# Axial attention over eight images: two residual tile sets used in turn, and several small tiles folded into larger ones

## The chip, the cores and the metric

The kernel runs on one core of one Trainium2 chip. The time is the device time of one execution in microseconds (us), the median of a few runs. The core has five instruction queues that meet only in semaphores: TensorE (PE; its weight loads are listed apart as PEld), VectorE (DVE), ScalarE (ACT), GpSimd (POOL) and SyncE (SP). SyncE computes nothing and issues DMAs; ScalarE issues some too. All DMAs of the core are carried by the same 16 DMA engines.

## The reference

The input is x, 8 images of 512 channels, 128 rows and 128 columns, in float32. A 1x1 convolution makes q, k and v of 64 channels each; channels attend to channels, once for each column (contracting over rows) and once for each row (contracting over columns). Then a 1x1 convolution goes back to 512 channels and x is added.

```
qkv = einsum('bchw,oc->bohw', x, qkv_w) + qkv_b
q, k, v = split(qkv, 3, axis=1)
out_h = einsum('bwqk,bkhw->bqhw', softmax(einsum('bqhw,bkhw->bwqk', q, k)), v)
out_v = einsum('bhqk,bkhw->bqhw', softmax(einsum('bqhw,bkhw->bhqk', q, k)), v)
out = einsum('bchw,oc->bohw', gamma * (out_h + out_v), out_w) + out_b + x
```

## The kernel before

Each image is worked in two stages, and the projection of the image before runs beside them.

**Row stage**, 16 steps of 8 image rows. A step takes two chunks of x (1 MiB each, tiles `x1_0` and `x1_1`, called slots 0 and 1 below), and TensorE multiplies them with the qkv weights in four groups of 16 matmuls (`qkv`, L412): the first two groups read slot 0, the last two slot 1. VectorE adds the bias to q and k and writes them to `qk_t` (L763); ScalarE copies v to `v_t` (L618). TensorE transposes v (L460) and multiplies q with k for each row (`step`, L467); VectorE subtracts the row maximum into `es` (L777), ScalarE takes the exponential into `pr` (L634), GpSimd normalises it; ScalarE places the transposed probabilities on the diagonal of `bd` (L608), and TensorE multiplies with v (L433). GpSimd also copies `qk_t` into the big array `QK` (`copy_qk`, L280), which holds q and k of the whole image for the second stage.

**Column stage** (`middle`): QK is transposed in place, channel by channel (L525), and 16 groups of 8 columns go through the same attention in 8 turns, with `es`, `pr` and `pt`.

**Projection of the image before.** Its 16 steps have four units each, one for every 128 output channels. A unit is four matmuls (`project`, L397) into one pair of PSUM banks and one VectorE instruction (L732) that adds the bias and x. That x is loaded a second time, 512 KB per unit, into the residual tile `x2[o]`; the sum is written over it and stored from there. The next unit's matmuls wait until the sum has been read out of PSUM (L394).

The steps of a row stage go in rounds of four: in the first step of a round no projection runs (the quiet step below), in the other three one projection step each, so that 12 of the 16 lie in the row stage and 4 in the column stage. Image 0 has none beside it, and the projection of image 7 runs alone at the end (the tail).

**The queues.** ScalarE issues the loads of x1: slot 0 again after group 2 of a step has been read out, slot 1 after group 4 (L625), each for the next step. SyncE issues everything of x2 in program order (`load`, L210, and `step`, L215): it waits for the sum of unit o, stores it, then waits for the store of unit o-1 to end (L212) and loads unit o-1 of the next step into the same tile. On TensorE round 0 of an image is written out and rounds 1 to 3 are a loop over one body (L560); the images are a loop too (L572). In the tail x is loaded into sets of free tiles (`x_end`): x2, x1 and four in QK; after the four stores of a step SyncE loads the set that they free.

Of the kernel before, what the change touches and what calls it, by code (L numbers as in the profile page):

```python
# [12 lines left out]
D = C // 8  # L13
# [20 lines left out]
SETS = 6  # L34
# [4 lines left out]
def axial_attention(nc, x, wqkv_t, qkv_b, wo_t, out_b, gamma, out):  # L39
# [17 lines left out]
    with ExitStack() as ctx:  # L57
# [3 lines left out]
        def sem(name):  # L61
# [20 lines left out]
        x2 = [sb(f"x2_{o}", [P, ROWS * W]) for o in range(OC)]  # L82

        x_end = [[x2[o][:] for o in range(OC)],
                 [x1[o // 2][:].rearrange("p k n -> p (k n)")[:, o % 2 * ROWS * W:(o % 2 + 1) * ROWS * W]
                  for o in range(OC)]]
        x_end += [[QK[:].rearrange("p q r d -> p (q r d)")[:, (n * OC + o) * ROWS * W:(n * OC + o + 1) * ROWS * W]
                   for o in range(OC)] for n in range(SETS - 2)]
        qk_t = sb("qk_t", [P, 2, PAIRS, 2, D])
# [3 lines left out]
        v_t = sb("v_t", [P, PAIRS, 2, D])  # L93

        es = [sb(f"es{i}", [P, GPAIRS, D]) for i in range(2)]
# [4 lines left out]
        bd = sb("bd", [P, PAIRS, 2 * D])  # L100
        pt = [sb(f"pt{i}", [P, GW, D]) for i in range(2)]
        wo_raw = qk_t[:, 0, :, :, :].rearrange("p j a d -> p (j a d)")
# [23 lines left out]
        qk_stored = sem("qk_stored")  # L126
# [10 lines left out]
        pv_done = sem("pv_done")  # L137
        bd_ready = sem("bd_ready")
# [60 lines left out]
        def _(sp):  # L199
# [9 lines left out]

            def load(b, s, o, t):  # L210

                sp.wait_ge(stored[o], 16 * t + 1)  # L212
                sp.dma_start(x2[o][:], xo[b, o, :, bass.ds(s * (ROWS * W), ROWS * W)]).then_inc(x2_loaded[o], 16)

            def step(b, s, following):  # L215

                t = b * STEPS + s
                for o in range(OC):
                    sp.wait_ge(added, OC * t + o + 2)
                    sp.dma_start(yo[b, o, :, bass.ds(s * (ROWS * W), ROWS * W)], x2[o][:]).then_inc(stored[o], 16)  # L220
                    if o > 0:
                        load(*following, o - 1, t + 1)
                load(*following, OC - 1, t + 1)
# [10 lines left out]
            def load_end(s):  # L234
                for o in range(OC):
                    n = s % SETS
                    if s >= SETS:
                        sp.wait_ge(end_stored[n][o], stores(n, s // SETS))
                    sp.dma_start(x_end[n][o], xo[B - 1, o, :, s * ROWS * W:(s + 1) * ROWS * W])\
                      .then_inc(end_loaded[n][o], 16)  # L240

            sp.wait_ge(qkv_done, B * STEPS * PAIRS + 1)
            load_end(1)
            sp.wait_ge(eh_done, B * GROUPS + 1)
            for s in range(2, SETS):
                load_end(s)
            for s in range(STEPS):
# [4 lines left out]
                if s + SETS < STEPS:  # L252
                    load_end(s + SETS)
# [6 lines left out]
        def _(pool):  # L260
# [4 lines left out]
            opened(pool, qk_stored, late_kept, v_norm, h_norm, s_lo)  # L265


            qk_due, split_due = pool.alloc_register("qk_due"), pool.alloc_register("split_due")
            pool.reg_mov(qk_due, PAIRS + 1)
# [3 lines left out]

            def copy_qk(b, s):


                pool.wait_ge(qk_kept, qk_due)
                pool.reg_add(qk_due, qk_due, PAIRS)
                for q in range(2):
                    nc.gpsimd.tensor_copy(QK[:, q, bass.ds(s * ROWS, ROWS), :],  # L280
                                          qk_t[:, q].rearrange("p j a d -> p (j a) d")).then_inc(qk_stored, 1)
# [35 lines left out]
            def round_of_steps(b, r):  # L317
                for u in range(ROUND):
# [6 lines left out]
                    copy_qk(b, s)  # L325
# [12 lines left out]
            def image(b, second):  # L338
                if second:
                    pool.wait_ge(h_norm, b * GROUPS + 1)  # L340
                    low_parts(b - 1, 0, S, 0, qk_stored, 2 * b * STEPS + 1)
                    copy_qk(b, 0)
                    with pool.Fori(1, BESIDE) as s:
                        norm_rows(b, s - 1)
                        low_parts(b - 1, s, S, s, v_norm, b * STEPS + s + 1)
                        copy_qk(b, s)
# [30 lines left out]
        def _(pe):  # L377
# [129 lines left out]
            def middle(b, second):  # L507
                if not second:
                    pe.wait_ge(consts_ready, 4)
# [406 lines left out]
```

## Time and profile before

| | |
|---|---|
| median of 3 runs | 2947.73 us (2939.09 to 2958.58) |
| the profiled execution | 2949.89 us, of which 2948.0 us span |
| PE busy, PEld busy | 2646.6 us (90%), 2407.2 us (82%) |
| DVE, ACT, POOL busy | 1453.6 us (49%), 807.8 us (27%), 683.0 us (23%) |
| TensorE clock granted, mean | 0.969 of 2.4 GHz |
| DMA, whole span | 808.75 MB, mean 274 GB/s |
| SP's queue q1, ACT's queue q10 | 50.0% and 29.8% of the 16 DMA engines' time |

Busy time is the time in which an engine's instructions were under way; a wait is put down to what ended it. The row stage of image 1 runs from 284 to 553 us of the span, that of image 7 from 2427 to 2703, the tail from 2790 to the end.

### The profile page before, as it was taken

The page shows a single profiled execution, that of the slowest core. Times are in us where ns is not written, and L with a number is a line of the kernel's source. Part 1 is how long each engine was busy: PE and PEld are TensorE (multiplying, and loading weights), DVE is VectorE, ACT ScalarE, POOL GpSimd, SP SyncE. Part 2 cuts the span into 40 slices and gives each one's busy share as a digit, 9 for nine tenths or more (in the row PEclk, how much of TensorE's full clock was granted, in tenths as well). Part 3 has the DMA queues.
Part 4 walks back from the last instruction along what each step waited for, and adds up shares of the span by engine and source line. Part 5 has one row for each costly group of instructions (what it writes and reads, how often), then busy time and mean ns, then how long its engine had stood idle before and what let it go on. Part 6 is the DMA issues. An engine that isn't in the chain of part 4 may idle for free.

```text
span 2948.0 us, 63296 instructions
## 1 busy us (share of the span) xinstructions
PE 2646.6 (90%) x21504; PEld 2407.2 (82%) x21504; DVE 1453.6 (49%) x2436; ACT 807.8 (27%) x1921; POOL 683.0 (23%) x865
## 2 busy tenths in 40 slices
PE   8998999989999899998999989998999989999863
PEld 8997888878888788877888788887888878889642
DVE  2235444564446544474444744448444474445762
ACT  1224222332224322242222422224222242223410
POOL 1111222222222222222222212222222222222331
PEclk9999999999999999999999999999999999999986
DMA  6550889868998689976899778997788868897899
GB/s 190 161 171 15 301 301 306 275 227 289 315 311 278 224 298 313 303 265 235 301 311 315 261 238 303 307 310 254 242 301 304 294 230 272 299 313 245 310 396 389
DMA packets 284100, 808.75 MB, mean 274 GB/s; under 512 B 20992, under 2 KB 21632, under 8 KB 283904
## 3 DMA queue, kind: packets, MB, share of 16 engines
q1 hardware_dynamic: 148736, 537.66, 50.0%
q10 hardware_dynamic: 135168, 268.45, 29.8%
q8 instruction: 126, 2.06, 0.3%
q14 instruction: 70, 0.57, 0.1%
HBM read 537.59 MB, written 268.44 MB: 273 GB/s over the span
## 4 chain that ended last, share of the span: by engine, by line
PE 44%; DMA 30%; issue 13%; DVE 6%; POOL 2%; ACT 1%; SPq 1%; POOLq 0%; ACTq 0%; DVEq 0%
PE psum L412 29%; DMA out<-x 15%; DMA x<-x 13%; PE psum L397 8%; DVE x L732 3%; PE psum L433 2%; DMA out<-QK 2%; POOL pr L332 1%; PE psum L525 1%; PE psum L467 1%; POOL s_hl L307 1%; PE psum L503 1%; PE psum L460 1%; PE psum L423 1%; ACT s_hl L597 1%
## 5 line engine op out<-in xcount | busy, mean ns | idle before, releaser
L412 PE MATMUL psum<-wqkv,x 128*128 128x192 f32 x8192 | 1459.7, 334 | 96.9 <-DMA x<-x 66.2
L412 PEld LDWEIGHTS psum<-wqkv,x 128*128 128x128 f32 x8192 | 1380.2, 195 | 142.4 <-issue 99.7
L732 DVE SCALAR_TENSOR_TENSOR x<-psum,bias_o,x 128x1024 f32<-128x1024 f32 x472 | 605.4, 1284 | 278.2 <-PE psum L397 146.1
L763 DVE TENSOR_TENSOR qk_t<-psum,bias_qkv 128x256 f32<-128x256 f32 x512 | 217.1, 424 | 907.7 <-PE psum L412 907.3
L397 PE MATMUL psum<-s_hl,wo_hi 128*128 (+1 forms) x1024 | 469.3, 458 | 121.0 <-DVE x L732 83.1
L618 ACT ACTIVATE v_t<-psum 128x128 f32<-128x128 f32 x512 | 141.9, 277 | 1332.5 <-DVE qk_t L763 1332.3
L397 PE MATMUL psum<-s_hl,wo_lo 128*128 (+1 forms) x1024 | 413.7, 404 | 0.0
L397 PEld LDWEIGHTS psum<-s_hl,wo_hi 128*128 128x128 f32 x1024 | 199.2, 195 | 188.3 <-DVE x L732 103.6
L307 POOL TENSOR_TENSOR s_hl<-S_late,s_hl (+1 forms) x182 | 231.6, 1273 | 289.1 <-ACT s_hl L597 244.8
L280 POOL COPY QK<-qk_t 128x512 f32 (+1 forms) x256 | 149.7, 615 | 640.5 <-DVE qk_t L763 640.5
L286 POOL TENSOR_TENSOR pr<-pr,rs 128x256 f32<-128x256 f32 x128 | 78.5, 613 | 650.6 <-DVE rs L744 650.6
L397 PEld LDWEIGHTS psum<-s_hl,wo_lo 128*128 128x128 f32 x1024 | 199.9, 195 | 24.1
L525 PE MATMUL psum<-ident,QK 128*128 128x128 f32 x1024 | 157.8, 311 | 11.5 <-DVE QK L809 11.5
L525 PEld LDWEIGHTS psum<-ident,QK 128*128 128x128 f32 x1024 | 154.0, 258 | 14.9 <-DVE QK L809 13.1
L332 POOL TENSOR_TENSOR pr<-pr,rs 128x256 f32<-128x256 f32 x128 | 78.1, 613 | 376.9 <-DVE rs L799 376.9
L503 PEld LDWEIGHTS psum<-V,pt 64*64 64x64 f32 x4096 | 132.3, 134 | 35.8 <-issue 35.3
L503 PE MATMUL psum<-V,pt 64*64 64x64 f32 x4096 | 149.2, 221 | 6.8 <-ACT pt L647 6.8
L307 POOL TENSOR_TENSOR s_hl<-S,s_hl (+1 forms) x74 | 94.1, 1271 | 259.3 <-ACT s_hl L597 242.5
L752 DVE COPY S<-psum 128x512 f32 (+1 forms) x128 | 88.5, 692 | 106.1 <-PE psum L433 106.1
L433 PE MATMUL psum<-V,bd 128*128 (+1 forms) x1024 | 139.4, 278 | 0.0
L629 ACT ACTIVATE V<-psum,bias_v 128x512 f32 (+1 forms) x128 | 93.1, 728 | 163.8 <-PE psum L460 163.8
L433 PEld LDWEIGHTS psum<-V,bd 128*128 128x128 f32 x1024 | 133.8, 189 | 0.0
(41 smaller groups left out, 1858.6 us busy)
## 6 DMA issues: line engine op xcount, KB each, us to landing
x<-x ACTq DMA_DIRECT2D x256, 1024.0 KB, 7.5
x<-x SPq DMA_DIRECT2D x472, 512.0 KB, 6.3
out<-x SPq DMA_DIRECT2D x472, 512.0 KB, 7.0
QK<-x SPq DMA_DIRECT2D x40, 512.0 KB, 5.7
out<-QK SPq DMA_DIRECT2D x40, 512.0 KB, 8.5
wqkv<-wqkv_t SPq DMA_DIRECT2D x1, 384.0 KB, 7.0
qk_t<-wo_t SPq DMA_DIRECT2D x2, 128.0 KB, 7.8
bias_qkv<-qkv_b SPq DMA_DIRECT2D x1, 64.0 KB, 7.0
```

The source lines that it names most:

```text
L280: nc.gpsimd.tensor_copy(QK[:, q, bass.ds(s * ROWS, ROWS), :], qk_t[:, q].rearrange("p j a d -> p (j a) d")).then_inc(qk_stored, 1)
L307: nc.gpsimd.tensor_tensor(parts[other, :], held[half, bass.ds(at * PAIRS, PAIRS), :] .rearrange("p j w -> p (j w)"), parts[half, :].bitcas ...
L332: nc.gpsimd.tensor_tensor(pr[k][:], pr[k][:], rs[k][:].unsqueeze(2).broadcast_to([P, GPAIRS, D]), ALU.mult).then_inc(h_norm, 1)
L397: last = nc.tensor.matmul(to[:, a, :], w[:, o * P:(o + 1) * P], s_hl[:, bass.ds(t & 1, 1), a, :], start=(k == 0), stop=(k == 1))
L412: last = nc.tensor.matmul(bank[p % 2][:, r * 3 * D:(r + 1) * 3 * D], x1[slot][:, k, at:at + W], wqkv[:, k, :], start=(k == 0), stop=(k == ...
L433: last = nc.tensor.matmul(ov_ps[:, j * W:(j + 1) * W], bd[:, j, :], V[:, bass.ds(s, 1), :, j, :].rearrange("p o w c -> p (o w) c"), start= ...
L503: last = nc.tensor.matmul(oh_bank[k][half, w * D:(w + 1) * D], pt[k][half, at, :], V[half, :, col // 2, :, col % 2], start=True, stop=True)
L525: last = nc.tensor.transpose(ch_bank[q][:, c * P:(c + 1) * P], QK[:, ch // D, :, ch % D], ident[:])
L618: nc.scalar.activation(v_t[:, 2 * p % PAIRS:2 * p % PAIRS + 2, 2 * p // PAIRS, :], bank[p % 2][:, 0:6 * D].rearrange("p (r d) -> p r d", r ...
L629: nc.scalar.activation(V[:, bass.ds(s, 1), :, :, :].rearrange("p o w j c -> p j (o w) c"), vt_ps[:].rearrange("p (j w c) -> p j w c", j=PA ...
L732: nc.vector.scalar_tensor_tensor(out=x_in, in0=ps.rearrange("p a n -> p (a n)"), scalar=bias_o[:, o:o + 1], in1=x_in, op0=ALU.add, op1=ALU ...
L763: nc.vector.tensor_tensor(qk_t[:, :, j:j + 2, 2 * p // PAIRS, :], bank[p % 2][:, 0:6 * D].rearrange("p (r q d) -> p q r d", r=2, q=3)[:, 0:2],
```

## The change

- **Two x2 sets.** `x2` becomes one tile with two sets of four; step t uses set t & 1. SyncE, behind the sum of unit o, waits for the store of the same unit one step earlier, stores unit o, and at once loads unit o of the next step into the other set.
- **Tail.** Seven sets instead of six (both x2 sets, x1, four in QK), and a set's loads are issued one by one between the stores of the following step.
- **q and k straight into QK.** The bias instruction writes its rows into QK; TensorE's row attention reads them there. `qk_t`, GpSimd's copies and their waits go. Since the operands' addresses then depend on the step, TensorE's row steps are all written out.
- **In place.** VectorE subtracts into `pr`, ScalarE takes the exponential in place; `es` goes. VectorE's subtraction waits for the transposes that read the previous probabilities out of `pr`.
- **Shared tiles.** `v_t` is a view of `pt[0]`, `bd` one of `pt[1]`, `wo_raw` lies in V. `bd` is therefore set to zero at every image's start instead of once.

The core of the diff:

```
-SETS = 6
+SETS = 7
-        x2 = [sb(f"x2_{o}", [P, ROWS * W]) for o in range(OC)]
+        x2 = sb("x2", [P, 2, OC, ROWS * W])
...
             def load(b, s, o, t):
-                sp.wait_ge(stored[o], 16 * t + 1)
-                sp.dma_start(x2[o][:], xo[b, o, :, bass.ds(s * (ROWS * W), ROWS * W)]).then_inc(x2_loaded[o], 16)
+                sp.dma_start(x2_set(t, o), xo[b, o, :, bass.ds(s * (ROWS * W), ROWS * W)]).then_inc(x2_loaded[o], 16)
...
                 for o in range(OC):
                     sp.wait_ge(added, OC * t + o + 2)
-                    sp.dma_start(yo[b, o, :, bass.ds(s * (ROWS * W), ROWS * W)], x2[o][:]).then_inc(stored[o], 16)
-                    if o > 0:
-                        load(*following, o - 1, t + 1)
-                load(*following, OC - 1, t + 1)
+                    sp.wait_ge(stored[o], 16 * t + 1)
+                    sp.dma_start(yo[b, o, :, bass.ds(s * (ROWS * W), ROWS * W)], x2_set(t, o)).then_inc(stored[o], 16)
+                    load(*following, o, t + 1)
...
+                    if s > 0 and s - 1 + SETS < STEPS:
+                        load_end(s - 1 + SETS, o)
...
-            def copy_qk(b, s):
...
-                        row = qk_t[:, :, 2 * x + y // 2, y % 2, :]
+                        row = s * ROWS + y % 2 * PAIRS + 2 * x + y // 2
...
-                    round_of_steps(b, 0)
-                    with pe.Fori(1, STEPS // ROUND) as r:
+                    for r in range(STEPS // ROUND):
                         round_of_steps(b, r)
...
-                dve.wait_ge(ev_done, t + 1)
-                dve.wait_ge(qk_stored, 2 * t + 1)
                 for p in range(PAIRS):
                     dve.wait_ge(qkv_done, t * PAIRS + p + 2)
-                    nc.vector.tensor_tensor(qk_t[:, :, j:j + 2, 2 * p // PAIRS, :],
+                    nc.vector.tensor_tensor(QK[:, :, bass.ds(s * ROWS + 2 * p, 2), :],
...
-                dve.wait_ge(v_exp, t + 1)
+                dve.wait_ge(pv_done, t + 1)
                 dve.wait_ge(v_max, t + 2)
-                nc.vector.tensor_tensor(es[0][:], pairs(e_ps), over(mx[0], D), ALU.subtract).then_inc(v_sub, 1)
+                nc.vector.tensor_tensor(pr[0][:], pairs(e_ps), over(mx[0], D), ALU.subtract).then_inc(v_sub, 1)
...
             def image(b, second):
                 if second:
+                    dve.wait_ge(oh_done[1], b * TURNS + 1)
+                nc.vector.memset(bd, 0.0).then_inc(bd_zero, 1)
```

The order of instructions moves on three engines. First SyncE, its loop over the steps of an image; `out<-x_2` is the store of unit 2, `x_1<-x` the load of unit 1 of the next step. Before:

```order
L220 DMA out<-x_1 128x1024
L212 ISA
L213 ISA [waits stored0]
L213 DMA x_0<-x 128x1024
L219 REGISTER_ALU
L220 ISA [waits added]
L220 DMA out<-x_2 128x1024
L213 ISA [waits stored1]
L213 DMA x_1<-x 128x1024
```

And with the change (the tile's name no longer tells the unit; the semaphore does):

```order
L222 ISA [waits stored1,added]
L222 DMA out<-x 128x1024
L214 ISA
L214 DMA x<-x 128x1024
L220 REGISTER_ALU
L222 ISA [waits stored2,added]
L222 DMA out<-x 128x1024
L214 ISA
L214 DMA x<-x 128x1024
```

Before, each load stands behind a wait for the store issued just ahead of it or one sooner; with the change a load follows its unit's store directly, and the wait, for a store one step old, stands ahead of the store.

Second VectorE, the loop over the row steps of image 0, from one bias to the next. Before:

```order
L759 ISA [waits ev_done]
L761 ISA [waits qk_stored]
L763 TENSOR_TENSOR qk_t<-psum,bias_qkv 128x2x2x64 [waits qkv_done]
L742 TENSOR_REDUCE sm<-pr 128x4 [waits v_exp]
L744 RECIPROCAL rs<-sm 128x4 [waits v_sum]
L761 REGISTER_ALU
L763 TENSOR_TENSOR qk_t<-psum,bias_qkv 128x2x2x64 [waits qkv_done]
```

With the change:

```order
L743 ISA [waits qkv_done]
L743 TENSOR_TENSOR QK<-psum,bias_qkv 128x2x128
L724 REGISTER_ALU
L725 TENSOR_REDUCE sm<-pr 128x4 [waits v_exp]
L727 RECIPROCAL rs<-sm 128x4 [waits v_sum]
L742 REGISTER_ALU
L743 ISA [waits qkv_done]
L743 TENSOR_TENSOR QK<-psum,bias_qkv 128x2x128
```

The waits for GpSimd's copy and for the last row attention are gone from the step's start, and the bias writes to QK.

Third TensorE, the end of the first row step and the start of the second in image 0. Before:

```order
L460 MATMUL psum<-ident,v_t 128x128 [waits v_kept] x3
L467 MATMUL psum<-qk_t 64x64 [waits qk_kept,v_sub]
L467 MATMUL psum<-qk_t 64x64 x7
L564 UNCONDITIONAL_BRANCH
L564 ISA
L408 ISA [waits x1_loaded0]
L412 MATMUL psum<-wqkv,x_0 128x192 [waits v_kept]
```

With the change:

```order
L447 MATMUL psum<-ident,pt 128x128 [waits v_kept] x3
L454 MATMUL psum<-QK 64x64 [waits qk_kept,v_sub]
L454 MATMUL psum<-QK 64x64 x7
L399 MATMUL psum<-wqkv,x_0 128x192 [waits v_kept,x1_loaded0]
L399 MATMUL psum<-wqkv,x_0 128x192 x7
```

The branch into the loop is gone and the next step follows as straight code; the matmuls and their waits stand in the same order.

## Rows read from the trace of the kernel before

**Rows 1.** Windows: stretch us, PE PEld DVE ACT POOL busy, PEclk, DMA share, GB/s.
```profile
284.24:552.58 268.34, 252.52 (x1689) 236.01 (x1687) 118.36 (x188) 60.22 (x149) 65.49 (x84) 0.99 0.87 297
...
2427.03:2703.38 276.35, 258.10 (x1687) 241.35 (x1687) 117.73 (x187) 60.09 (x149) 65.51 (x84) 0.97 0.84 286
sum 1914.99, PE 1800.12 PEld 1683.67 DVE 821.94 ACT 421.43 POOL 458.63; mean PE 257.16 PEld 240.52 DVE 117.42 ACT 60.20 POOL 65.52
...
25.35:204.85 179.50, 178.75 (x1321) 175.90 (x1318) 52.39 (x127) 40.51 (x113) 24.87 (x42) 1.00 0.53 164
...
2790.00:2948.00 158.00, 85.17 (x252) 52.13 (x250) 80.50 (x64) 17.63 (x28) 36.83 (x29) 0.79 1.01 393
```

**Rows 2.** Timeline of PE, one round of image 4: start, length, [idle before <-ended by].
```profile
1419.75 5.47 PE L412 MATMUL psum<-wqkv,x 128*128 128x192 f32 x32
...
1435.85 4.54 PE L412 MATMUL psum<-wqkv,x 128*128 128x192 f32 x16 [2.27 <-DMA x<-x]
...
1454.02 2.87 PE L412 MATMUL psum<-wqkv,x 128*128 128x192 f32 x16
...
1461.17 2.76 PE L412 MATMUL psum<-wqkv,x 128*128 128x192 f32 x16
...
1470.52 2.87 PE L412 MATMUL psum<-wqkv,x 128*128 128x192 f32 x16
...
1478.84 0.50 PE L397 MATMUL psum<-s_hl,wo_hi 128*128 x1 [1.93 <-DVE x L732]
1479.88 4.44 PE L412 MATMUL psum<-wqkv,x 128*128 128x192 f32 x16
...
1490.98 8.23 PE L412 MATMUL psum<-wqkv,x 128*128 128x192 f32 x48
```

**Rows 3.** Waits, whole span: who <- for whom: us in total, times, longest.
```profile
DVE x L732 <- DMA x<-x: 120.7, 65, 4.2
...
PE psum L397 <- DVE x L732: 83.1, 82, 4.2
...
PE psum L412 <- DMA x<-x: 66.2, 51, 9.7
...
PE psum L412 <- issue: 25.7, 6, 4.7
```

**Rows 4.** Waits of SyncE's queue, whole span.
```profile
SPq L213 <- DMA out<-x: 1240.3, 332, 8.0
```

**Rows 5.** Chain that ended last, through the same round: start, length, what.
```profile
1425.92 9.79 DMA x<-x
...
1454.52 8.15 DMA out<-x
...
1463.85 8.32 DMA out<-x
...
1472.39 4.99 DMA x<-x
```

**Rows 6.** Landing of ScalarE's x1 loads: image 0's rows, then images 1 to 7.
```profile
DMA to landing us min/median/max: 5.2/5.3/5.4
...
DMA to landing us min/median/max: 5.2/7.6/10.7
```

**Rows 7.** Timeline of ACT, the x1 loads issued in the same round.
```profile
1461.11 0.38 ACTq L583 DMA_DIRECT2D x<-x  x1
1468.37 0.38 ACTq L583 DMA_DIRECT2D x<-x  x1
...
1488.76 0.38 ACTq L583 DMA_DIRECT2D x<-x  x1
```

**Rows 8.** Timeline of PE behind the image loop's branch, image 5.
```profile
1707.94 4.53 PE L412 MATMUL psum<-wqkv,x 128*128 128x192 f32 x13 [3.92 <-issue]
```

**Rows 9.** DMA queues from 284 to 416 us, instruction blocks: packets, MB, share.
```profile
q8 instruction: 7, 0.11, 0.5%
```

**Rows 10.** Groups by line: busy us, mean ns | idle before.
```profile
L873 DVE MEMSET bd<- 128x512 f32 x1 | 0.5, 485 | 2.3 <-issue 2.3
```

More of the change, by code:

```diff
@@ L137, in axial_attention @@
         pv_done = sem("pv_done")
+        bd_zero = sem("bd_zero")
         bd_ready = sem("bd_ready")
@@ L230, in _, with load_end @@
                 step(b, STEPS - 1, (b + 1, 0))
-            def load_end(s):
-                for o in range(OC):
[L236 to L246, printed above, removed]
+            def load_end(s, o):
+                n = s % SETS
+                if s >= SETS:
+                    sp.wait_ge(end_stored[n][o], stores(n, s // SETS))
+                sp.dma_start(x_end[n][o], xo[B - 1, o, :, s * ROWS * W:(s + 1) * ROWS * W])\
+                  .then_inc(end_loaded[n][o], 16)
+            for o in range(OC):
+                sp.wait_ge(stored[o], 16 * (B - 1) * STEPS + 1)
+                load_end(1, o)
+            sp.wait_ge(qkv_done, B * STEPS * PAIRS + 1)
+            for o in range(OC):
+                load_end(2, o)
+            sp.wait_ge(eh_done, B * GROUPS + 1)
+            for s in range(3, SETS):
+                for o in range(OC):
+                    load_end(s, o)
             for s in range(STEPS):
@@ L465, in step @@
                     for x in range(2):
-                        row = qk_t[:, :, 2 * x + y // 2, y % 2, :]
-                        last = nc.tensor.matmul(e_ps[x * D:(x + 1) * D, y * D:(y + 1) * D], row[:, 0], row[:, 1],
-                                                start=True, stop=True)
+                        row = s * ROWS + y % 2 * PAIRS + 2 * x + y // 2
+                        last = nc.tensor.matmul(e_ps[x * D:(x + 1) * D, y * D:(y + 1) * D], QK[:, 0, row, :],
+                                                QK[:, 1, row, :], start=True, stop=True)
                 last.then_inc(ev_done, 1)
@@ L558, in image @@
                 if second:
-                    round_of_steps(b, 0)
-                    with pe.Fori(1, STEPS // ROUND) as r:
+                    for r in range(STEPS // ROUND):
                         round_of_steps(b, r)
                 else:
-                    step(b, 0, False, None)
-                    with pe.Fori(1, STEPS) as s:
-                        step(b, s, True, None)
+                    for s in range(STEPS):
+                        step(b, s, s > 0, None)
                 middle(b, second)
@@ L790, in shifted @@
                 dve.wait_ge(h_max, n + 2)
-                nc.vector.tensor_tensor(es[k][:], pairs(e_bank[k]), over(mx[k], D), ALU.subtract)\
+                if isinstance(i, int) and i == 0:
+                    dve.wait_ge(pv_done, (b + 1) * STEPS + 1)
+                else:
+                    dve.wait_ge(ph_done, n)
+                nc.vector.tensor_tensor(pr[k][:], pairs(e_bank[k]), over(mx[k], D), ALU.subtract)\
                   .then_inc(h_sub[k], 1)
@@ L861, in image @@
                 if second:
+                    dve.wait_ge(oh_done[1], b * TURNS + 1)
+                nc.vector.memset(bd, 0.0).then_inc(bd_zero, 1)
+                if second:
                     round_of_steps(b, 0)
```

62 lines of the change are left out of this document (21 added, 41 removed).

## The prediction

> **What bounds the kernel now.** I read the windows of the seven row stages with residual work (images 1 to 7) first, then the waits, then one round of four steps in TensorE's own timeline, then the chain through that round.
>
> The windows say how much there is to win. Seven row stages last 1915.0 us in sum and TensorE is busy for 1800.1 of them [rows 1]. What they would last without a wait is built from two clean steps. Image 0 has no projection, and 14 steps there take 179.50 us, 12.82 each [rows 1]. A step with four projection units takes 1470.52 - 1454.02 = 16.50 us when nothing is late [rows 2]. A row stage has four of the first kind and twelve of the second: 4 x 12.82 + 12 x 16.50 = 249.3 us, 1745.0 for seven. So 170.0 us are lost: 114.9 idle (1915.0 - 1800.1), the rest work at the lower clock after an idle stretch, as the group of 16 matmuls at 1479.88 shows, 4.44 us long instead of 2.76 [rows 2].
>
> The waits say for what: TensorE's L397 for VectorE's residual add (83.1 us), and L412 for x1 (66.2, of which 9.7 at the start) [rows 3]. VectorE itself waits 120.7 us for x2 to land [rows 3], and SyncE's queue stands 1240.3 us at L213, for a store to leave the x2 tile that the next load wants [rows 4]. In the round at 1419.75 the chain is a store of 8.15 us, the next store of 8.32, then a load, then the add; the projection behind it starts 1.93 us late [rows 2, 5].
>
> x1 is late in another place. The load issued at 1425.92, in the step without units, takes 9.79 us, and the next step begins 2.27 us late [rows 2, 5]. It travels beside the x2 stores and loads which that same chain pushed into this step.
>
> **The change part by part.**
>
> *Two x2 sets.* SyncE no longer waits for the store just issued; it issues store and next load together behind each add, and the load has a step's time. By VectorE's next add it is 16.5 us old, and the longest DMA of this round took 9.79 [rows 5]. So the wait for x2 goes from the row stages. With it goes the traffic in the quiet step: its slot-0 load is issued 6.2 us after the step's start (1425.92 against 1419.75) and is wanted 12.82 after it, 6.6 us later. The last pair, 1 MiB, was issued near the step's start and takes 2.7 us at the tail's 393 GB/s [rows 1], so this load lands in about the 5.3 us of image 0 [rows 6], in time.
>
> What is late next is x1 in the steps with units, since the same bytes now come with no pause. Such a step moves 2 MiB of x1 and 4 MiB of x2, 6.29 MB in 16.50 us: 381 GB/s, 97% of the 393 that the tail reaches with its DMA engines full [rows 1]. Its slack is short. The slot-0 load issued at 1461.11 is wanted at 1470.52, 9.4 us later; the slot-1 load of 1468.37 is wanted 7.15 us into the next step (1461.17 - 1454.02), at 1477.67, 9.3 us later [rows 2, 7]. In the quiet step slot 1, issued at 1488.76, is wanted at 1490.98 + 5.47, 7.7 us later [rows 2, 7]. Landing time lies between 5.3 us (nothing beside it) and 10.7 (the longest), median 7.6 [rows 6]. With the queues 97% full it is nearest the upper rows; I take 9.6 us in steps with units, 0.3 us over the slack, and in the quiet step's slot 1, where the traffic is ending, half way from 7.7 to 9.6, a loss of 1.0. Per image 12 x 0.3 + 4 x 1.0 = 7.6 us, 53 for seven. At 9.3 or less it is near nothing; at 10.7 it is 12 x 1.4 + 4 x 3.0 = 28.8 per image, 202 in all.
>
> The Trainium skill's page "DMA: Bandwidth & Descriptors", section "Queues, rings and completion order", says that a DMA engine takes turns between the queue rows that have work, a packet at a time. By that rule SyncE's 4 KB packets would get two thirds beside ScalarE's 2 KB ones, and 1 MiB of x1 would need about 8.0 us of transfer and, with the 2.6 that the lone load has over its bytes, 10.6 us in all, as an estimate. The trace's longest landing, 10.7 us, agrees; its median does not, as SyncE's queue was often standing. By the rule alone the sum would end at the starvation rival's time below.
>
> *What stays.* After an image's loop branch TensorE waits for nothing that the profile shows (25.7 us in six times [rows 3]) and restarts slowly: 13 matmuls in 4.53 us where 2.3 would do [rows 8]. That loss of 2.2 us, six times, is 13 of the 170; the branch stays. At stake: 170 - 13 = 157. Gain in the row stages: 157 - 53 = **104 us**.
>
> *Rows unrolled on TensorE.* The order of matmuls is the same. Round 0 of each image is already straight code, and it fetched 7 blocks of instructions in 132 us [rows 9] without a stall in the timeline; the loop's turn costs nothing there either (1490.98 follows its predecessor as any step does [rows 2]). I take 0; if each further block stalled as the image's branch does, see the rivals.
>
> *q and k straight into QK; in-place shift and exponential; shared tiles.* GpSimd loses its copies; nobody waits for it in the row steps, so 0. The new waits (the subtraction for the transposes of the previous probabilities, v_t and bd for the columns' pt) are for matmuls that stand earlier in TensorE's order than the one already waited for: 0, and behind VectorE's subtraction stands only the next step's bias, which waits for matmuls of its own. The memset of bd, 0.49 us [rows 10], is hidden behind the image's branch, but at the kernel's start it stands between weights and first bias: +0.5 us.
>
> *Middle and tail.* Part of L397's wait lies in the column stage, where VectorE's order and not x2 ends most of it; it can give 0 to 5 us, I take 3. The tail is full of DMA: share 1.01 for 158 us [rows 1]. A seventh set moves no byte less, and SyncE reaches the end's first loads only after the last adds, as before; loads that start some microseconds earlier give 0 to 5, I take 2.
>
> Sum: 104 + 3 + 2 - 0.5 = 108.5 us less than the profiled execution's 2949.9 us, 2841.4. The median of the runs shown is 2.2 us lower, so **2839 us**.
>
> **The rivals.**
>
> *x1 has room.* If SyncE's queue empties between adds, x1 lands within 9.3 us, and 157 - 5 + 5 = 157 us go: 2791. For it: the median landing, 7.6. Against: 97% full.
>
> *x1 takes most of it back.* Landing 10.1 in steps with units and in the quiet one: 12 x 0.8 + 4 x 2.4 = 19.2 per image, 134 in all; gain 157 - 134 + 5 = 28, so 2920.
>
> *x1 starves: slower.* One mechanism, the two queues sharing the DMA engines in every step. The break-even is 157 / 7 = 22.4 us per image, which 12 x (L - 9.3) + 4 x (L - 7.7) passes at L = 10.4. At the longest landing of 10.7 it is 202 - 157 - 5 = 40 us slower: 2988. Against: a slower step gives SyncE's queue time to empty, so not all loads can meet the worst.
>
> *Straight code stalls.* Rounds 1 to 3 were one loop body and are now three, some 138 us more of straight code, so about seven more blocks per image; each at the 4.3 us of the image's branch, in seven images, is 211 us, more than all gains: about 3050. Round 0 speaks against it.
>
> **How the numbers follow.** Chances: forecast 0.55, room 0.25, taken back 0.12, starved 0.05, stalls 0.03. Range **2790 to 2915**: it takes in the room case and most of the forecast's own bounds (landings from 9.4 to 9.9 give 2810 to 2895), and reaches near the case that takes most back; some 0.15 is left out. What a measurement here can tell from no change is about 1%, 29.5 us. Faster by more than that: 0.55 + 0.25 + half of 0.12 = 0.86. Within 1%: the other half and a little of the starved case, 0.08. Slower: 0.06.
>
> **What would show it.** Right: VectorE's wait for x2 near nothing in the row stages and no L397 wait of 2 us at the end of a round; SyncE's wait for stores nearly gone; the step after the quiet one on time; L412's wait for x1 moved into steps with units, about 50 us in sum with the start; row stages near 257 us. x1 landings say which rival holds: median under 9 is room, over 10 starvation. Wrong: a wait "issue" before L412 within rows, row stages over 265 us, or a tail with idle DMA engines.

## The result, and the profile after

The changed kernel takes **3028.74 us** (median of 4 runs, 3020.85 to 3035.05) where the kernel before took 2948.72 beside it: a ratio of 1.027, 95% interval 1.0228 to 1.0312. It is slower by some 80 us, where the prediction had it 109 us faster; 3029 lies outside the range as well.

The profiled execution has a span of 3032.9 us against 2948.0. The windows of the seven row stages say where the 85 us are. The first, the last and the sum of the seven, and the last 158 us of the tail, of the changed kernel (columns as in [rows 1]):

```profile
287.97:575.96 287.99, 261.66 (x1689) 244.25 (x1687) 119.17 (x189) 60.26 (x149) 46.77 (x52) 0.96 0.82 280
...
2505.65:2798.10 292.45, 263.94 (x1686) 246.98 (x1687) 118.49 (x188) 60.14 (x149) 46.78 (x52) 0.95 0.80 277
...
sum 2009.58, PE 1835.41 PEld 1719.37 DVE 828.38 ACT 421.75 POOL 327.54; mean PE 262.20 PEld 245.62 DVE 118.34 ACT 60.25 POOL 46.79
...
2875.00:3032.90 157.90, 96.47 (x308) 56.34 (x302) 82.08 (x66) 20.87 (x34) 41.02 (x32) 0.71 1.01 410
```

The row stages last 2009.6 us where they lasted 1915.0 [rows 1]: 94.6 more, of which 59.3 are idle time of TensorE (174.2 against 114.9) and 35.3 slower work behind the idle stretches. Everything else together is 10 us shorter. The waits of TensorE, VectorE's for x2, and those of SyncE's queue, whole span (who <- for whom: us in total, times, longest):

```profile
PE psum L399 <- DMA x<-x: 181.9, 89, 12.1
...
PE psum L384 <- DVE x L715: 27.5, 66, 1.3
PE psum L399 <- issue: 25.8, 6, 4.4
```
```profile
DVE x L715 <- DMA x<-x: 14.5, 12, 1.2
```
```profile
SPq L221 <- DVE x L715: 1287.7, 112, 294.0
SPq L222 <- DVE x L715: 888.9, 336, 9.2
```

Against [rows 3, 4] (L399 was L412, L384 was L397): the wait for the residual add fell from 83.1 to 27.5 us and its longest from 4.2 to 1.3; VectorE's for x2 fell from 120.7 to 14.5, and SyncE's 1240.3 us for stores in the row steps are gone. In their place TensorE waits 181.9 us for x1, where it waited 66.2. The x1 loads in images 1 to 7 tell why; they landed in 5.2/7.6/10.7 before [rows 6]:

```profile
DMA to landing us min/median/max: 5.2/10.3/13.8
```

One round shows the new shape. TensorE's timeline of image 4 from the quiet step at 1466.21 to the next at 1542.08 (start, length, in brackets the idle time before and what ended it):

```profile
1466.21 5.47 PE L399 MATMUL psum<-wqkv,x 128*128 128x192 f32 x32 [1.23 <-DMA x<-x]
...
1474.34 4.54 PE L399 MATMUL psum<-wqkv,x 128*128 128x192 f32 x16 [2.66 <-DMA x<-x]
...
1483.62 2.87 PE L399 MATMUL psum<-wqkv,x 128*128 128x192 f32 x16
...
1500.13 2.87 PE L399 MATMUL psum<-wqkv,x 128*128 128x192 f32 x16
...
1511.12 4.54 PE L399 MATMUL psum<-wqkv,x 128*128 128x192 f32 x16 [3.66 <-DMA x<-x]
...
1542.08 4.22 PE L399 MATMUL psum<-wqkv,x 128*128 128x192 f32 x14 [3.24 <-DMA x<-x]
```

The step behind the quiet one starts on time (1483.62), as predicted. x1 is late in the second step with units (1511.12, the load issued at 1498.11), for the quiet step's first half (1542.08) and for its second (1474.34). The four steps of this round by windows, first of the kernel before (the round of [rows 2]), then of the changed one; the last two columns are the DMA engines' share and GB/s:

```profile
1419.75:1435.85 16.10, 13.13 (x99) 12.52 (x95) 4.94 (x12) 4.84 (x12) 4.87 (x6) 1.00 0.98 331
1435.85:1454.02 18.17, 18.17 (x111) 17.17 (x111) 7.70 (x11) 3.42 (x9) 4.88 (x6) 0.91 0.67 228
1454.02:1470.52 16.50, 16.50 (x114) 15.48 (x111) 7.84 (x13) 4.15 (x11) 4.88 (x6) 1.00 0.93 302
1470.52:1490.98 20.46, 18.53 (x114) 17.15 (x111) 9.47 (x14) 2.96 (x9) 2.33 (x4) 0.92 0.96 332
```
```profile
1466.20:1483.60 17.40, 14.73 (x94) 14.17 (x94) 2.89 (x7) 3.81 (x10) 3.69 (x4) 0.90 0.57 213
1483.60:1500.10 16.50, 16.50 (x114) 15.51 (x110) 8.39 (x13) 4.15 (x11) 3.72 (x4) 1.00 0.78 244
1500.10:1522.30 22.20, 18.54 (x115) 17.15 (x111) 8.86 (x14) 4.23 (x11) 3.69 (x4) 0.92 0.92 336
1522.30:1542.10 19.80, 16.56 (x113) 15.48 (x111) 9.95 (x16) 3.59 (x10) 1.17 (x2) 1.00 0.92 305
```

Before, the quiet step's DMA engines were the fullest of the round (0.98); now they stand at 0.57, and the second and third steps with units carry the traffic and are long. These full steps move 305 to 336 GB/s as means over a whole step. Within the second one, from 1501 to 1509 us, both queues are under way and the engines move 408 GB/s, as in the tail; almost the whole load issued at 1498.11 passes there, with one third of the bytes (q10 carries x1, q1 is SyncE's; packets, MB, share):

```profile
1501.00:1509.00 8.00, 6.46 (x37) 5.76 (x35) 4.34 (x7) 1.62 (x5) 1.17 (x2) 1.00 1.03 408
```
```profile
q1 hardware_dynamic: 602, 2.21, 68.6%
q10 hardware_dynamic: 521, 1.04, 34.0%
```

### The profile page after: what moved, and what is told of

Its sections match the earlier page's. It is cut to its first block, busy times and chain, and to the rows that moved or that the text cites. A ratio compares the mean times of both kernels' runs of the same rounds, so it can differ in the third digit from the quotient of the medians.

```text
span 3032.9 us, 63333 instructions
## 1 busy us (share of the span) xinstructions
PE 2691.1 (89%) x21504; PEld 2443.7 (81%) x21504; DVE 1462.0 (48%) x2443; ACT 808.7 (27%) x1921; POOL 533.8 (18%) x609
## 3 DMA queue, kind: packets, MB, share of 16 engines
q8 instruction: 192, 3.15, 0.4%
## 4 chain that ended last, share of the span: by engine, by line
PE 45%; DMA 26%; issue 20%; DVE 3%; POOL 2%; ACT 1%; POOLq 0%; DVEq 0%; ACTq 0%; SPq 0%
PE psum L399 31%; DMA x<-x 23%; PE psum L384 7%; DMA out<-x 2%; PE psum L420 1%; POOL pr L325 1%; DMA out<-QK 1%; PE psum L509 1%; PE psum L454 1%; POOL s_hl L301 1%; DVE QK L743 1%; PE psum L490 1%; PE psum L410 1%; PE psum L447 1%; DVE x L715 1%
## 5 line engine op out<-in xcount | busy, mean ns | idle before, releaser
L399 PE MATMUL psum<-wqkv,x 128*128 128x192 f32 x8192 | 1501.6, 341 | 208.4 <-DMA x<-x 181.9
L399 PEld LDWEIGHTS psum<-wqkv,x 128*128 128x128 f32 x8192 | 1413.0, 199 | 260.8 <-issue 182.8
L743 DVE TENSOR_TENSOR QK<-psum,bias_qkv 128x256 f32 (+1 forms) x512 | 217.5, 425 | 1082.5 <-PE psum L399 1082.5
L715 DVE SCALAR_TENSOR_TENSOR x<-psum,bias_o,x 128x1024 f32 (+1 forms) x480 | 615.4, 1284 | 184.3 <-PE psum L384 143.0
L601 ACT ACTIVATE pt<-psum 128x128 f32<-128x128 f32 x512 | 142.2, 278 | 1448.8 <-DVE QK L743 1448.7
L384 PE MATMUL psum<-s_hl,wo_hi 128*128 128x512 f32 (+1 forms) x1024 | 472.2, 461 | 46.7 <-DVE x L715 27.5
L384 PE MATMUL psum<-s_hl,wo_lo 128*128 128x512 f32 (+1 forms) x1024 | 414.6, 405 | 0.0
L384 PEld LDWEIGHTS psum<-s_hl,wo_hi 128*128 128x128 f32 x1024 | 199.9, 195 | 113.2 <-DVE x L715 45.7
L384 PEld LDWEIGHTS psum<-s_hl,wo_lo 128*128 128x128 f32 x1024 | 200.7, 196 | 23.7
L509 PE MATMUL psum<-ident,QK 128*128 128x128 f32 x1024 | 156.9, 310 | 11.5 <-DVE QK L793 11.5
L420 PE MATMUL psum<-V,pt 128*128 128x128 f32 x1024 | 139.4, 278 | 0.0
L420 PEld LDWEIGHTS psum<-V,pt 128*128 128x128 f32 x1024 | 133.8, 189 | 0.0
L579 ACT ACTIVATE s_hl<-S_late (+1 forms) x182 | 114.7, 630 | 50.2 <-PE psum L384 30.7
```

The costliest lines, as they stand in the source:

```text
L384: last = nc.tensor.matmul(to[:, a, :], w[:, o * P:(o + 1) * P], s_hl[:, bass.ds(t & 1, 1), a, :], start=(k == 0), stop=(k == 1))
L399: last = nc.tensor.matmul(bank[p % 2][:, r * 3 * D:(r + 1) * 3 * D], x1[slot][:, k, at:at + W], wqkv[:, k, :], start=(k == 0), stop=(k == ...
L420: last = nc.tensor.matmul(ov_ps[:, j * W:(j + 1) * W], bd[:, j, :], V[:, bass.ds(s, 1), :, j, :].rearrange("p o w c -> p (o w) c"), start= ...
L509: last = nc.tensor.transpose(ch_bank[q][:, c * P:(c + 1) * P], QK[:, ch // D, :, ch % D], ident[:])
L579: nc.scalar.activation(s_hl[half, bass.ds(t & 1, 1), a, :].rearrange("p o n -> p (o n)"), held[half, bass.ds(at * PAIRS, PAIRS), :] .rearr ...
L601: nc.scalar.activation(v_t[:, 2 * p % PAIRS:2 * p % PAIRS + 2, 2 * p // PAIRS, :], bank[p % 2][:, 0:6 * D].rearrange("p (r d) -> p r d", r ...
```

## The experiments

The theory after the result: the second set took away SyncE's pacing, its traffic piled up in two steps of the round, and x1, with two slots and 7.7 to 9.4 us of slack, is late there. The first rival: the rest of the change (q and k into QK, shared tiles, unrolled rows) costs the time. All ratios are against the kernel before on the same chip (2952 to 2966 us there). For every run the table gives the mean length of a step by its place in the round, from the start of the step's first L399 matmul to the next step's (so idle time ahead of a step counts to the one before it; steps 1 to 14 of images 1 to 7), and in brackets the MB of SyncE's queue that began in it, both worked out from the trace's records:

```
                 quiet        first        second       third      round
before         15.3 (3.1)   17.0 (2.2)   17.1 (3.1)   19.4 (4.2)   68.9
after          16.8 (1.5)   16.8 (2.0)   20.4 (5.0)   19.1 (4.0)   73.0
one set        15.3 (3.1)   16.9 (2.1)   17.4 (3.2)   19.8 (4.2)   69.4
two, paced     15.1 (3.1)   16.7 (2.1)   17.4 (3.2)   19.6 (4.2)   68.8
thin loads     13.9 (0.8)   16.5 (1.8)   16.6 (2.6)   16.7 (2.6)   63.7
held loads     14.4 (2.6)   16.7 (2.1)   20.8 (5.1)   17.3 (2.8)   69.2
even           16.4 (3.2)   17.7 (2.1)   17.4 (4.0)   17.5 (3.3)   69.0
near           16.2 (3.2)   17.5 (2.1)   17.7 (4.0)   17.3 (3.3)   68.7
near, mended   17.3 (3.0)   16.6 (2.1)   17.4 (4.0)   17.3 (3.5)   68.6
x1 halves      12.8 (2.4)   16.5 (2.6)   16.5 (3.0)   19.5 (4.4)   65.4
x1 whole       12.9 (2.4)   16.5 (2.6)   16.5 (3.0)   22.5 (4.4)   68.4
halves, lag    13.1 (2.7)   16.5 (2.1)   17.1 (3.6)   18.9 (4.1)   65.6
halves, shift  12.8 (2.8)   16.5 (1.5)   16.9 (3.8)   19.7 (4.4)   65.9
shift and lag  13.1 (2.9)   16.5 (1.1)   18.2 (4.3)   19.3 (4.3)   67.2
```

**One set again, the rest of the change kept.**

```diff
-                return x2[:, bass.ds(t & 1, 1), o, :]...
+                return x2[:, 0, o, :]
...
             def load(b, s, o, t):
+                sp.wait_ge(stored[o], 16 * t + 1)
...
-                    sp.wait_ge(stored[o], 16 * t + 1)
                     sp.dma_start(yo[...], x2_set(t, o)).then_inc(stored[o], 16)
-                    load(*following, o, t + 1)
+                    if o > 0:
+                        load(*following, o - 1, t + 1)
+                load(*following, OC - 1, t + 1)
```

> The changed kernel with one set of x2 tiles again and SyncE's old order (a store, then the load of the tile before it once that tile's store has landed); q and k into QK, the shared tiles, the unrolled rows and the seven sets at the end stay. Theory (the second set lets SyncE push all its traffic into the steps with units, where x1 then starves): row stages back near 273 us each, L399's wait for x1 back near 66 us from 182, a time of 2935 to 2955 us. Rival (the rest of the change costs the time: more code, new waits, shared tiles): row stages stay near 286 us and the time at 3010 us or more.

Measured 1.0002 (0.9976 to 1.0029), 2967.1 us where the kernel before takes 2965.7 on that chip. TensorE's waits are those of before again:

```profile
PE psum L386 <- DVE x L717: 96.2, 90, 3.1
PE psum L401 <- DMA x<-x: 72.9, 54, 11.6
PE psum L401 <- issue: 25.2, 7, 5.1
```

So the second set alone, with the SyncE order that goes with it, makes the kernel slower; q and k, the shared tiles and the straight code cost nothing that can be measured.

**Two sets, SyncE paced as with one.** SyncE issues the load of o - 1 into the other set only when the last store of that tile number has landed, as in the diff above.

> Two sets stay, but SyncE issues a load only once the store of the same tile number in the other set has landed, one unit later, as it did with one set: the x2 traffic is paced by its own landings. Theory (what the second set took away is the pacing, which gave x1 its turn and put traffic into the step without units): 2935 to 2975 us, x1 landing near 7.6 us again. Rival (bytes alone: the queues together are too slow for a step with units however they are ordered): no better than 3000 us, since the same bytes go in the same steps.

Measured 1.0065 (1.0031 to 1.0099), 2979.5 us: just past the expected 2975, on a chip where the kernel before takes 2965.7. The trace is of the fastest of its five executions (2961 us). There the table's row is that of one set to 0.3 us a step, and x1's median landing in the whole run is 7.5 us. Beside the six x1 loads of a round that are wanted in the quiet step and in the second and third steps with units, 1.3 MB of SyncE's began between issue and landing in the mean, as in the kernel before; in the changed kernel it is 2.6. So a second set that is paced costs 0.7% and not 2.7: what did most of the harm was the loss of the wait that paced SyncE.

**A quarter of each x2 load.** Only 32 of 128 partitions are loaded, so the residual sums are made of stale data.

```diff
-                sp.dma_start(x2_set(t, o), xo[b, o, :, ...])
+                sp.dma_start(x2_set(t, o)[0:32], xo[b, o, 0:32, ...])
```

> The changed kernel, but each x2 load brings only the first 32 of 128 partitions (both sets are filled once at the start, and the rest is added from stale data): a step with units moves 4.7 MB instead of 6.3. Theory (x1 is late for the bytes beside it): x1 lands in 7 to 8 us in steps with units, L399's wait for x1 falls from 182 to under 40 us, row stages near 255 us, 2790 to 2840 us in all. Rival (the rest of the change costs the time, or x1's own two slots do): above 2980 us.

Measured 0.9523 (0.9492 to 0.9555), 2818.3 us. The waits of TensorE for x1 and the sum of the seven row stages:

```profile
PE psum L400 <- DMA x<-x: 32.1, 19, 11.5
```
```profile
sum 1787.11, PE 1762.15 PEld 1661.08 DVE 829.44 ACT 421.54 POOL 327.64; mean PE 251.74 PEld 237.30 DVE 118.49 ACT 60.22 POOL 46.81
```

11.5 of the 32.1 us are the wait at the start. Row stages of 255.3 us are 6 from the 249.3 that the prediction built from clean steps: with fewer bytes beside x1 its two slots are enough, and nothing else in the change stands in the way.

**Dealing the loads out otherwise.** Four runs keep two sets and change only where SyncE's twelve loads of a round stand. First, the last step's four loads held until its four stores are issued (`held` in the projection's steps 2, 5 and 8):

```diff
-                    load(*following, o, t + 1)
+                    if not held:                
+                        load(*following, o, t + 1)
+                if held:
+                    for o in range(OC):
+                        load(*following, o, t + 1)
```

> The changed kernel, but in the last step of rounds 0 to 2 SyncE first issues its four stores and then the four loads, so that 2.1 MB of x2 move from that step into the quiet step behind it, whose DMA engines now stand idle for 0.4 of the time. Theory (concentration): the slot loads for the quiet step, now 11.7 and 11.9 us, land in 9 to 10 and the gap ahead of it goes, but x1 in the quiet step lands later than its 5.5 us; a net gain of 5 to 8 us per image, 2970 to 3000 us. Rival (bytes alone, full queues in every step): what one step gains the next loses, 3020 us or more.

Measured 0.9905 (0.987 to 0.994), 2939.9 us, more than expected: issuing 2 MB of loads behind the third step's stores took 1.8 us off it and 2.4 off the quiet one. What stays is the second step, 20.8 us with 5.1 MB of SyncE's beside 2.1 of x1's. The next run deals the loads evenly (three, three, two, and one for each group of rows of the quiet step):

```diff
+                        for p, (at, q) in enumerate([(s + 1, 2), (s + 1, 3), (s + 2, 0), (s + 2, 1)]):
+                            sp.wait_ge(qkv_done, quiet_due)
+                            load(b, at, q)
```

> Two sets as in the changed kernel, but SyncE's loads are dealt out over the round: of the twelve loads three stand in the first step with units, three in the second, two in the third, and four in the quiet step, one for each of its groups of rows (a load now runs up to two projection steps ahead, in the set whose store has landed). Theory (concentration: bytes of a step against what its DMA engines carry): steps with units move 5.8, 5.8 and 5.2 MB instead of 6.3, 6.3 and 6.3, the quiet one 4.2 instead of 2.1; the second step with units, 20.8 us in the run with held loads, falls to 17 to 18, row stages to 258 to 264 us, 0.955 to 0.975 of the kernel before. Rival (a round is full over all four steps, so that only the run with held loads' order was lucky): no better than that run's 0.99.

Measured 0.9998 (0.9977 to 1.0019), against the theory. The second step fell to 17.4 us as expected, but x1's slot-0 load of the quiet step now landed in 8.9 us in the mean (5.6 after the change) and the first step with units began 2.3 us late. The same four loads were then issued together behind the round's last store:

> The run with evenly dealt loads, with one difference: the four loads given to the quiet step are issued together behind the last store of the round, so early in that step, and no longer one beside each of its groups of rows. Theory (what the even run lost was x1's slot-0 load of the quiet step, issued 6.2 us into it and wanted 6.6 us later: it landed in 8.9 us beside those loads and the next step began 2.3 us late): that gap falls under 1 us as in the run with held loads, the first step with units and the others stay at 17 to 17.5, so a round of 66 to 67 us, row stages of 262 to 266, 0.965 to 0.98 of the kernel before. Rival (the engines are full over the round, whatever the order): 0.99 to 1.00 again.

Measured 0.9964 (0.9934 to 0.9995). The edit missed its aim: the fourth load waits for the one before it into the same tile, which stood behind the round's last store, and in image 4 it was issued 7.7 to 8.7 us into the quiet step, beside x1. Mended by moving that earlier load one unit ahead:

```diff
-                return [[], [(s + 1, 0)], [], [(s + 1, 1)]][o]
+                return [[], [(s + 1, 0)], [(s + 1, 1)], []][o]
```

> The run with the four loads given together behind the round's last store, mended: there the last of the four waited until the load before it into the same tile had landed, was issued 7.7 to 8.7 us into the quiet step, and x1's load of 6.3 us ran beside it. That earlier load now stands one unit earlier, so all four are issued within some 4 us. Theory (the order of the traffic decides, not its sum over the round): x1's slot-0 load of the quiet step lands in 7.4 us as in the run with held loads and the gap ahead of the first step with units falls from 2 to about 1 us; 0.975 to 0.99 of the kernel before. Rival (the round is full and every order loses about the same): 0.99 to 1.00 again, what the quiet step gains going to the steps with units.

Measured 0.992 (0.9895 to 0.9946). The gap ahead of the first step with units fell from 2.0 to 0.3 us in the mean, but the quiet step's second half, whose load had landed in 7.7 us, now waits 2.7 us for one that takes 10.1: SyncE moves 2.5 MB beside that load, where it moved 1.3. The time is the rival's, and the wait for x1 is hardly smaller than the 122.0 us of the run before it:

```profile
PE psum L425 <- DMA x<-x: 113.4, 68, 11.2
```

So order gives back what the change lost, about 3%, and no more: rounds of 68.6 to 69.2 us are those of before. Two of these runs gain 1% beyond that. In the held run it lies mostly behind the rows: its row stages are 10.6 us shorter than those with one set on the same chip (1929.3 against 1939.9), its span 32, of which 10 in the tail and 11 in the column stages. In the mended run it lies in the rows, as far as traces from two chips can be compared (1905.3 us against 1915.0 before). In each of these orders some x1 load of a round stood beside SyncE's traffic for longer than its slack.

**Slack for x1 in place of the second set.** One x2 set, and the 16 KB that come free make x1 two whole-step tiles in four halves, each loaded two steps ahead.

```diff
-        x1 = [sb(f"x1_{i}", [P, KT, CHUNK * W]) for i in range(SLOTS)]
-        x2 = sb("x2", [P, 2, OC, ROWS * W])
+        x1 = [sb(f"x1_{i}", [P, KT, ROWS * W]) for i in range(2)]
+        x2 = sb("x2", [P, 1, OC, ROWS * W])
...
-                         (b, s + 1) if u < ROUND - 1 else after)
+                         (b, s + 2) if u < ROUND - 2 else after and (after[0], after[1] + u - (ROUND - 2)),
+                         u & 1)
```

> One set of x2 tiles and SyncE's old order, as in the run with one set, and the 16 KB per partition that come free go to x1: two whole-step tiles, each loaded in two halves of 2 KB rows, two steps ahead instead of one, so a load has some 16 us more until it is wanted. Theory (x1 is late because it has two slots and 7.7 to 9.4 us of slack): the waits of TensorE for x1 within the rows go (about 56 us of the 66), those for the residual add stay at about 80 to 90 us; 0.975 to 0.99 of the kernel before. Rival (the DMA engines are full over the round: by their busy shares on the page before, 12.6 MB of x2 at 365 GB/s and 8.4 MB of x1 at 306 take 61.9 us of a round's 62.3, so what x1 gains x2 loses): the wait for the add grows by what the wait for x1 gives up, 0.995 to 1.01.

Measured **0.972** (0.9682 to 0.9758), 2880.3 us: the best version here, faster than both kernels. TensorE's waits, then VectorE's for x2, then the sum of the row stages:

```profile
PE psum L383 <- DVE x L715: 100.6, 93, 3.6
...
PE psum L398 <- DMA x<-x: 11.2, 1, 11.2
```
```profile
DVE x L715 <- DMA x<-x: 171.3, 100, 4.6
```
```profile
sum 1839.86, PE 1771.77 PEld 1668.28 DVE 827.08 ACT 421.31 POOL 327.53; mean PE 253.11 PEld 238.33 DVE 118.15 ACT 60.19 POOL 46.79
```

The only wait for x1 left is the first of the program. Three steps of a round run clean; the third step with units, 19.5 us, waits for x2. The rival, that x2 loses what x1 gains, came true in small part: against the run with one set, VectorE's wait for x2 grew from 140.0 to 171.3 us and TensorE's for the add from 96.2 to 100.6, while the wait for x1 fell from 72.9 to 11.2.

**Rows of 4 KB.** The same tiles, each in one load of 2 MiB instead of two halves.

```diff
-                    if following and 2 * (p + 1) % CHUNK == 0:
-                        load_x1(*following, 2 * p // CHUNK, i)
+                    if following and p == PAIRS - 1:
+                        load_x1(*following, i)
```

> The same memory as the run with x1 in halves, but each x1 tile comes in one load of 2 MiB with 4 KB rows, issued at the end of the step that used it: the size of x1's rows is the one difference that counts. Theory (2 KB rows cost the DMA engines more per byte, 306 against 365 GB/s): a round's transfers shrink from 61.9 to 57.5 us of engine time, x1's share of the engines falls from 30 to about 25%, and the time is 20 to 60 us below the run with halves. Rival (row size does not matter, bytes do): the two runs agree within 10 us, or this one is slower, as a step waits for all of its 2 MiB.

Measured 0.9977 (0.9956 to 0.9998), 2960.1 us: 80 slower than with halves. x1's queue, with halves and then whole (packets, MB, share of the 16 engines' time):

```profile
q10 hardware_dynamic: 135168, 268.45, 30.3%
```
```profile
q10 hardware_dynamic: 67584, 268.44, 28.4%
```

By share times span, a megabyte of x1 took 3.25 us of the engines with 2 KB rows and 3.13 with 4 KB: row size is worth 4% here, not the 16% expected, and the rates by queue that the expectation took from the page are no price of a row. The 2 MiB now come as a burst, TensorE's wait for the add is 146.0 us where it was 100.6, and the third step with units lasts 22.5 us. Row size and burst changed together, so the loss is put down to the burst by argument only.

**The last step of the round.** Two edits of the run with halves tried to shorten it. SyncE's loads one unit later, behind the store of o + 2 and across the step's end, so that its queue doesn't stand (`behind` in the second and third step with units; shortened to what happens inside a round):

```diff
-                    if o > 0:
-                        load(*following, o - 1, t + 1)
-                load(*following, OC - 1, t + 1)
+                    if o < 2 and behind:
+                        load(b, s, o + 2, t)
+                    if o > 1:
+                        load(*following, o - 2, t + 1)
```

> The run with four x1 halves and one x2 set, but within a round SyncE issues the load of tile o behind the store of tile o+2, across the step's end too, where it stood behind the store of o+1 and all four loads ahead of the next step's first store. There x1 was never late within the rows and only the last step of a round was long, 19.5 us for 16.5. Theory (SyncE's queue stands behind the landing of a store of 7.1 us while the units come every 4.1 us, so that its order falls behind by some 3 us a step): the last step falls to 17 us, row stages to 252 us, 0.94 to 0.955 of the kernel before. Rival (the DMA engines are full over the three steps with units, 18.9 MB in 49.5 us): the last step stays near 19.5 us, 0.965 to 0.98.

Measured 0.9787 (0.9745 to 0.9829): SyncE's queue waited 333.9 us for stores where it had waited 1245.8, and the last step is still 18.9 us. That is the rival's number, but it doesn't show full engines: each load is now issued a unit later, and VectorE's wait for x2 grew from 171.3 to 395.2 us. Then x1's loads of the last step moved a half step on; for each step of a round the groups of rows behind which a load stands, and its image, step, half and tile:

```diff
+                         ({1: [(b, s + 1, 1, 1)], 3: [(b, s + 2, 0, 0)]},
+                          {1: [(b, s + 1, 1, 0), (b, s + 2, 0, 1)], 3: [(b, s + 2, 1, 1)]},
+                          after and {1: [(*after, 0, 0)], 3: [(*after, 1, 0)]},
+                          after and {1: [(after[0], after[1] + 1, 0, 1)]})[u] or {})
```

> The run with four x1 halves and one x2 set, with ScalarE's x1 loads moved a half step later from the last step of a round on: the last step issues one half (it issued two), the quiet step two, the first step with units three, the next two. In that run the last step moved 6.5 MB in 19.5 us (335 GB/s) and the first step with units 4.8 MB in 16.5 us (291). Theory (a step lasts as long as its bytes at some 345 GB/s, or as long as its matmuls, whichever is more): the last step moves 5.5 MB and falls to 16.5 to 17.5 us, the first with units stays under 17, row stages near 252 us, 0.945 to 0.96 of the kernel before. Rival (the last step waits for the chain store, load, add of the x2 tiles and not for bytes): it stays at 19 us or more, 0.97 as in that run.

Measured 0.9835 (0.9815 to 0.9855); the last step stays at 19.7 us. The edit did not take the bytes out of it: 4.35 MB of SyncE's and 2.07 of x1's began there, 4.37 and 2.14 in the run with halves. Both edits together:

> Both of the last two edits together: four x1 halves with the loads of the last step moved later, and SyncE's load of tile o behind the store of tile o+2 within a round. If bytes alone set the last step, this is no better than the run with the x1 loads moved (within 0.5%); if the chain of x2 landings sets it, this one falls to 0.94 to 0.95 and that run does not.

Measured 0.9896 (0.9842 to 0.995), worse than either, with 6.4 MB in the last step again. That a step lasts as long as its bytes was therefore not tried on the last step. That the rate is a fixed 345 GB/s does not hold: in the run with x1's loads moved the second step with units carries 6.26 MB in 16.9 us, 370 GB/s, and the last one 326. None of these orders of x2 and x1 shortens the round below the 65.4 us of the run with halves; only fewer bytes did (63.7). What sets the last step is not settled.

## Why the prediction was wrong

- **What bounds the kernel now** held: 170 us lost in the row stages, to the x2 chain at the end of a round and to x1 behind the quiet step. The thin loads reach 255.3 us a stage, near the 249.3 that was called possible.
- **Two x2 sets, the first half**, held: the wait for x2 all but went (14.5 us), SyncE no longer waits for stores, the quiet step's slot-0 load lands in 5.6 us in the mean (predicted 5.3) and the step behind it is on time.
- **The step that failed** is the second half, in the term for x1: "With the queues 97% full it is nearest the upper rows; I take 9.6 us in steps with units", 53 us in all. That x1 would be late there was right. But the 97% is a mean, 6.29 MB spread over 16.50 us, and the transfers are not spread. SyncE now issues store and load together with nothing to hold them back, and its traffic trails the adds: the second step with units gets 5.04 MB of it beside 2.1 of x1, 7.1 MB, 18.2 us even at the tail's 393 GB/s. When one of the six x1 loads named above is issued, 3.5 of SyncE's transfers are under way in the mean, where it was 2.5 before, and 2.6 MB of SyncE's begin before it lands, where it was 1.3. The difference takes 3.1 us at the 408 GB/s that both queues reach together, as an estimate; the landings grew by 3.0 us, from 7.82 to 10.85 in the mean (9.2 to 12.1 by place). The slowest are those of the second half of the second step with units, 12.1 us with a slack of 9.3. The rate of 393 that the prediction set as the limit was not the error. The wait for x1 became 181.9 us instead of about 50, and the row stages are 94.6 us longer, where 104 were to be gained.
- **The rival that came true** is "x1 starves", given 0.05: its break-even was a landing of 10.4 us (10.3 by its own formula) and its price at 10.7 was 2988 us. At the measured 10.85 its sum (12 x 1.55 + 4 x 3.15 = 31.2 us per image, 218 in all) gives about 3004; the other 25 us fit the slower work behind each idle stretch, which that sum left out and of which the changed kernel has 35.3 us more; that they are the same was not tried. The chance fell to the argument "a slower step gives SyncE's queue time to empty": it empties in the quiet step, 0.57, and not in the two that matter.
- The rule cited there from the Trainium skill, page "DMA: Bandwidth & Descriptors", section "Queues, rings and completion order", that an engine takes turns between queue rows, gave 10.6 us as an estimate. The trace agrees: x1 gets 1.04 MB beside SyncE's 2.21 from 1501 to 1509 us, one third, and the mean landing is 10.85 us. The prediction should have weighed this over the median of a kernel whose SyncE was often standing.
- **Rows unrolled, q and k, shared tiles** at 0: held, by the run with one set and by the wait "issue" at 25.8 us in six times, as before. **Start** +0.5: the first matmul came at 12.07 us instead of 9.74, so +2.3. **Middle** +3: the six column stages between row stages are 3.6 us shorter. **Tail** +2: from the last row stage's end 9.8 us shorter. These misses are small; the start's is on the bad side, the other two on the good one.

## What to carry over

Don't read a load's landing off the mean filling of a step. Ask how many bytes of the other queue pass between its issue and its landing, and count bytes by the step in which they move, not by the step that issues them. A wait that looks like loss can be the pacing that gives another stream its turn: before taking it away, look at which transfer has the least slack and what will then stand beside it. When memory allows one more buffer, try it on the stream with the least slack first; here 16 KB per partition for x1 gave 2.8%, and for x2 it cost 2.7%.

## What the runs showed of the hardware

- A load of x1 issued while nothing of SyncE's was under way had its first packet 1.05 us later and landed in 5.5 us (29 loads of the changed kernel; all loads counted here had no other x1 load under way). With two SyncE transfers under way the first packet came after 2.5 us (40 loads), with four after 2.7 (17 loads), and the landing was 8.9 and 11.7 us. A new transfer on the other queue may wait for its first turn. The number of transfers alone does not set that wait: in the kernel before it was 1.05 us with two under way (13 loads) and 1.7 with three (77 loads).
- Both queues together reach what SyncE's reaches alone: 408 GB/s at a share of 1.03 from 1501 to 1509 us, against 410 at 1.01 in the tail. In the changed kernel's second steps with units, the slices of 1 us in which each queue moved over 60 GB/s have a median of 410 GB/s (280 slices). In the kernel before, the same slices have a median of 285 at a share of 0.94 (156 slices); what makes the mixed traffic slower there stays open. Doubling x1's rows hardly changed the engines' time per megabyte (3.25 and 3.13 us).
